# The first slot of a ring filled by a transfer of 16 partitions and one of 112, in place of one of two chunks and one of five

## The chip, the cores and the metric

The kernel runs on one core of a Trainium2 chip. Time is the device time of one execution in microseconds (us), lower is better; the figure quoted is the median of several runs. Profiles are of one execution, taken by the hardware profiler.

## What is computed

```python
out = jnp.matmul(inputs, embeddings)              # (512, 12500) x (12500, 64), float32
s = jnp.sum(inputs, axis=-1, keepdims=True)
out = jnp.where(s > 0, out / s, jnp.zeros_like(out))
```

The kernel gets the two inputs side by side and bucket by bucket: `packed` has 12,500 rows of 64 + 512 float32, 2,304 bytes a row. Row b holds the embedding of bucket b and then the 512 inputs of bucket b. All of it, 28.8 MB, has to be read once; the output is 512 x 64.

## The kernel before, in words

A chunk is 128 rows of `packed`, one to a partition. The main part of the input goes through `ring`, a buffer in SBUF of three slots of seven chunks each. `rows_of(first, 7)` gives every partition seven rows that follow one another in memory, so that one slot is filled with 128 runs of 16,128 bytes, 2,016 KB in all. The ring goes round four times (`ROUNDS`), so twelve slots are filled. Behind it come `rest` (84 rows on 84 partitions, 189 KB), `shrinking` (transfers of four, two and two chunks) and `tail` (five chunks, one by one, the last cut in two).

All loads are issued by SyncE (SP) on one DMA queue, in that order. The first fill of the three slots (L131, L133) waits for nothing. Each later fill (L137) waits until the slot's three readers have let go of it: `slot_used[s]` counts them. The readers are TensorE, which multiplies each chunk into `products` (L159), VectorE, which adds five of the seven chunks into `lane_acc` (L215), and GpSimd, which adds the other two into `pool_acc` (L282). The latter two make the row sums s. After the last chunk TensorE brings products and sums together in `by_row` (L167), VectorE and ScalarE divide, and two DMAs write the output.

Slot 0 is special in its first round only: it is filled by two transfers, which both count up `slot_loaded[0]` by 16. `landed(0, 0)` is 32, so each of the three readers waits for both of them before it begins. The sizes of the two transfers stand in `FIRST_PIECES` (L25): all 128 partitions of chunks 0 and 1, then all 128 partitions of chunks 2 to 6. With `rows_of(0, 2)` and `rows_of(256, 5)` the first has runs of 4,608 bytes and the second runs of 11,520 bytes.

Of the kernel before, what the change touches and what calls it, by code (L numbers as in the profile page):

```python
# [9 lines left out]
P = 128  # L10
# [4 lines left out]
TILES = P // DIM  # L15
TILE_ROWS = ROWS // TILES
GROUPS = ROWS // P
TILE_GROUPS = GROUPS // TILES

CHUNKS = 7
SLOTS = 3
ROUNDS = 4
FIRST_PIECES = [2, 5]  # L25
SHRINKING = [4, 2, 2]
FIRST_SHRUNK = [sum(SHRINKING[:i]) for i in range(len(SHRINKING))]
TAIL = 5
# [1 line left out]
LANES_AHEAD_OF = 3  # L30
RING_END = ROUNDS * SLOTS * CHUNKS * P
SHRINKING_END = RING_END + sum(SHRINKING) * P
TAIL_END = SHRINKING_END + TAIL * P
REST = BUCKETS - TAIL_END
assert 0 < REST <= P and GROUPS == TILES * TILE_GROUPS and sum(FIRST_PIECES) == CHUNKS


LANES = 2
# [6 lines left out]
def pairs(size):  # L45

    mine = VECTOR_CHUNKS[size]
    return [(first, min(first + LANES, mine)) for first in range(0, mine, LANES)]


def landed(slot, round):

    return (round + (len(FIRST_PIECES) if slot == 0 else 1)) * 16


RING_PAIRS = len(pairs(CHUNKS))
RING_POOL = CHUNKS - VECTOR_CHUNKS[CHUNKS]
POOL_ADDS = ROUNDS * SLOTS * RING_POOL + 1 + sum(n - VECTOR_CHUNKS[n] for n in SHRINKING)


def weighted_mean_kernel(nc, packed, out):

    def rows_of(first, chunks):

        return packed[bass.ds(first, chunks * P), :].rearrange("(p c) f -> p c f", c=chunks)

    with ExitStack() as ctx:
        def sb(name, shape, dt=F32):
            return ctx.enter_context(nc.sbuf_tensor(name, shape, dt))
# [4 lines left out]
        def sem(name):  # L74
            return ctx.enter_context(nc.semaphore(name))

        ring = sb("ring", [P, SLOTS, CHUNKS, WIDTH])
        shrinking = sb("shrinking", [P, sum(SHRINKING), WIDTH])
# [16 lines left out]
        slot_loaded = [sem(f"slot_loaded{s}") for s in range(SLOTS)]  # L95
# [28 lines left out]
        def own(half):  # L124
            return slice(TILE_GROUPS * half, TILE_GROUPS * (half + 1))

        @block.sync
        def _(sp):
            for i, n in enumerate(FIRST_PIECES):
                first = sum(FIRST_PIECES[:i])  # L130
                sp.dma_start(ring[:, 0, first:first + n], rows_of(first * P, n)).then_inc(slot_loaded[0], 16)  # L131
            for s in range(1, SLOTS):
                sp.dma_start(ring[:, s], rows_of(s * CHUNKS * P, CHUNKS)).then_inc(slot_loaded[s], 16)  # L133
            with sp.Fori(1, ROUNDS) as r:  # L134
                for s in range(SLOTS):
                    sp.wait_ge(slot_used[s], r * READERS)
                    sp.dma_start(ring[:, s],  # L137
                                 rows_of((r * SLOTS + s) * (CHUNKS * P), CHUNKS)).then_inc(slot_loaded[s], 16)
            sp.dma_start(rest[0:REST, :], packed[TAIL_END:BUCKETS, :]).then_inc(rest_loaded, 16)  # L139
            for i, n in enumerate(SHRINKING):  # L140
                first = FIRST_SHRUNK[i]
                sp.dma_start(shrinking[:, first:first + n, :],  # L142
                             rows_of(RING_END + first * P, n)).then_inc(shrinking_loaded[i], 16)
            for c in range(TAIL - 1):
                at = SHRINKING_END + c * P
                sp.dma_start(tail[:, c, 1:], packed[at:at + P, :]).then_inc(tail_loaded[c], 16)
            at = TAIL_END - P
            cut = DIM + TILE_ROWS
            sp.dma_start(tail[:, TAIL - 1, 1:1 + cut], packed[at:at + P, 0:cut]).then_inc(last_loaded[0], 16)
            sp.dma_start(tail[:, TAIL - 1, 1 + cut:], packed[at:at + P, cut:]).then_inc(last_loaded[1], 16)  # L150
            sp.wait_ge(last_divided, 1)
            sp.dma_start(out[:, own(1), :], result[:, own(1), :]).then_inc(out_stored, 16)
            sp.wait_ge(out_stored, 32)

        @block.tensor
        def _(pe):
# [28 lines left out]
            with pe.Fori(0, ROUNDS) as r:  # L185
                for s in range(SLOTS):
                    pe.wait_ge(slot_loaded[s], landed(s, r))
                    for c in range(CHUNKS):
                        mm = multiply(ring[:, s, c, :], (s * CHUNKS + c) % TILES)
                    mm.then_inc(slot_used[s], 1)  # L190
# [22 lines left out]
        def _(dve):  # L213
# [9 lines left out]
            with dve.Fori(0, ROUNDS) as r:  # L223
                for s in range(SLOTS):
                    dve.wait_ge(slot_loaded[s], landed(s, r))
                    for i, (a, b) in enumerate(pairs(CHUNKS)):
                        add(ring[:, s, a:b, DIM:], b - a, (r * SLOTS + s) * RING_PAIRS + (i + 1))
                    dve.sem_inc(slot_used[s], 1)
# [51 lines left out]
        def _(pool):  # L280
# [14 lines left out]
            with pool.Fori(0, ROUNDS) as r:  # L295
                for s in range(SLOTS):
                    pool.wait_ge(slot_loaded[s], landed(s, r))
                    for i in range(RING_POOL):
                        add(ring[:, s, CHUNKS - RING_POOL + i, DIM:], (r * SLOTS + s) * RING_POOL + (i + 1))
                    pool.sem_inc(slot_used[s], 1)  # L300
# [27 lines left out]
```

## Time and profile before

| | |
|---|---|
| median of 3 runs | 76.78 us (76.77 to 77.07) |
| the profiled execution: its time | 76.91 us |
| its span in the profile | 75.1 us |
| TensorE, VectorE, GpSimd busy | 70%, 61%, 48% of the span |
| DMA | 28.95 MB, 385 GB/s over the span |

The span runs from the first to the last instruction that the profile shows; 1.8 us of the execution lie around it. A busy share is a mean over the span, and says by itself nothing of which engine sets the time. The page of the profile cuts the span into 40 slices of 1.88 us; a digit is the busy share of a slice in tenths.

### The profile page before, as it was taken

The page shows a single profiled execution, that of the slowest core. Times are in us where ns is not written, and L with a number is a line of the kernel's source. Part 1 is how long each engine was busy: PE and PEld are TensorE (multiplying, and loading weights), DVE is VectorE, ACT ScalarE, POOL GpSimd, SP SyncE. Part 2 cuts the span into 40 slices and gives each one's busy share as a digit, 9 for nine tenths or more (in the row PEclk, how much of TensorE's full clock was granted, in tenths as well). Part 3 has the DMA queues.
Part 4 walks back from the last instruction along what each step waited for, and adds up shares of the span by engine and source line. Part 5 has one row for each costly group of instructions (what it writes and reads, how often), then busy time and mean ns, then how long its engine had stood idle before and what let it go on. Part 6 is the DMA issues. An engine that isn't in the chain of part 4 may idle for free.

```text
span 75.1 us, 923 instructions
## 1 busy us (share of the span) xinstructions
PE 52.7 (70%) x298; PEld 17.7 (24%) x298; DVE 45.6 (61%) x51; ACT 2.4 (3%) x5; POOL 35.8 (48%) x37
## 2 busy tenths in 40 slices
PE   0000899996939859399495893967939759999930
PEld 0000224312313122031130321302213123226920
DVE  4400882946919559196492883937919559879350
ACT  6000000000000000000000000000000000003020
POOL 6100752916619258094490852916619248891000
PEclk9999999999999999999999999999999999999999
DMA  1999999999999999999999999999999899999502
GB/s 17 380 401 438 429 438 429 412 447 429 429 429 429 447 412 438 438 429 421 429 429 429 421 447 429 429 421 429 412 438 429 374 346 397 417 394 391 186 0 70
DMA packets 3555, 28.95 MB, mean 385 GB/s; under 512 B 398, under 2 KB 910, under 8 KB 1890
## 3 DMA queue, kind: packets, MB, share of 16 engines
q1 hardware_dynamic: 3410, 28.87, 92.4%
q10 hardware_dynamic: 144, 0.07, 0.3%
q8 instruction: 1, 0.02, 0.1%
HBM read 28.80 MB, written 0.13 MB: 385 GB/s over the span
## 4 chain that ended last, share of the span: by engine, by line
DMA 69%; PE 20%; SPq 4%; issue 2%; DVE 1%; DVEq 0%
DMA ring<-packed_dram 49%; DMA shrinking<-packed_dram 20%; PE products L159 16%; PE by_row L167 4%; SPq L131 1%; SPq L142 1%; SPq L137 1%; SPq L133 1%; SPq L139 1%; DVE scale L253 0%; DVE result L262 0%; DVE positive L245 0%; DVE inverse L247 0%; SPq L134 0%; DVEq L252 0%
## 5 line engine op out<-in xcount | busy, mean ns | idle before, releaser
L159 PE MATMUL products<-ring 128*64 128x512 f32 x168 | 45.5, 635 | 19.2 <-DMA ring<-packed_dram 19.2
L215 DVE TENSOR_TENSOR lane_acc<-ring,lane_acc 128x1024 f32<-128x1024 f32 (+1 forms) x36 | 37.8, 1051 | 23.6 <-DMA ring<-packed_dram 22.8
L282 POOL TENSOR_TENSOR pool_acc<-ring,pool_acc 128x512 f32<-128x512 f32 x24 | 30.6, 1276 | 30.8 <-DMA ring<-packed_dram 29.9
L159 PEld LDWEIGHTS products<-ring 128*64 128x64 f32 x168 | 13.2, 144 | 50.6 <-DMA ring<-packed_dram 28.3
L215 DVE TENSOR_TENSOR lane_acc<-shrinking,lane_acc 128x1024 f32<-128x1024 f32 x3 | 3.7, 1230 | 0.8 <-DMA shrinking<-packed_dram 0.8
L159 PE MATMUL products<-shrinking 128*64 128x512 f32 x16 | 3.9, 606 | 0.1
L167 PE MATMUL by_row<-tail 128*64 128x65 f32 x80 | 2.9, 223 | 0.0
L271 ACT COPY turned_in<-products 128x256 f32<-128x256 f32 x2 | 0.6, 376 | 66.5 <-PE products L159 66.5
L167 PEld LDWEIGHTS by_row<-tail 128*64 128x64 f32 x80 | 2.7, 138 | 0.6 <-DMA tail<-packed_dram 0.5
L282 POOL TENSOR_TENSOR pool_acc<-shrinking,pool_acc 128x512 f32<-128x512 f32 x2 | 2.6, 1276 | 0.2
L159 PEld LDWEIGHTS products<-shrinking 128*64 128x64 f32 x16 | 1.0, 136 | 2.8 <-DMA shrinking<-packed_dram 2.1
L303 POOL TENSOR_TENSOR pool_acc<-rest,pool_acc 84x512 f32<-84x512 f32 x1 | 1.3, 1272 | 0.3 <-POOL pool_acc L282 0.3
L245 DVE TENSOR_SCALAR positive<-by_row 128x2 uint32<-128x2 f32 x2 | 0.3, 154 | 1.8 <-PE by_row L167 1.8
L271 ACT ACT_TABLE_LOAD x1 | 1.3, 1283 | 0.7 <-PEq L321 0.7
L219 DVE MEMSET products<- 128x512 f32 x1 | 0.5, 485 | 0.9 <-PEq L321 0.9
L159 PE MATMUL products<-rest 84*64 84x512 f32 x2 | 1.0, 592 | 0.0
L221 DVE MEMSET lane_acc<- 128x1024 f32 x1 | 0.9, 912 | 0.2 <-issue 0.2
L167 PE MATMUL by_row<-identity,turned_in 128*64 128x64 f32 x16 | 0.7, 233 | 0.0
L237 DVE TENSOR_TENSOR lane_sum<-pool_acc,lane_acc 128x512 f32<-128x512 f32 x1 | 0.7, 687 | 0.0
L240 DVE TENSOR_TENSOR lane_sum<-lane_sum,lane_acc 128x512 f32<-128x512 f32 x1 | 0.7, 686 | 0.0
L285 POOL MEMSET pool_acc<- 128x512 f32 x1 | 0.5, 524 | 0.3 <-POOLq L321 0.3
L274 ACT ACTIVATE result<-by_row,scale 128x64 f32<-128x64 f32 x2 | 0.5, 310 | 3.3 <-DVE scale L253 3.3
(16 smaller groups left out, 4.4 us busy)
## 6 DMA issues: line engine op xcount, KB each, us to landing
ring<-packed_dram SPq DMA_DIRECT2D x11, 2016.0 KB, 10.6
ring<-packed_dram SPq DMA_DIRECT2D x1, 1440.0 KB, 6.6
shrinking<-packed_dram SPq DMA_DIRECT2D x1, 1152.0 KB, 13.2
shrinking<-packed_dram SPq DMA_DIRECT2D x2, 576.0 KB, 14.8
tail<-packed_dram SPq DMA_DIRECT2D x4, 288.0 KB, 15.9
ring<-packed_dram SPq DMA_DIRECT2D x1, 576.0 KB, 3.6
rest<-packed_dram SPq DMA_DIRECT2D x1, 189.0 KB
tail<-packed_dram SPq DMA_DIRECT2D x1, 160.0 KB, 16.2
```

The lines of the kernel that those rows point to most:

```text
L131: sp.dma_start(ring[:, 0, first:first + n], rows_of(first * P, n)).then_inc(slot_loaded[0], 16)
L133: sp.dma_start(ring[:, s], rows_of(s * CHUNKS * P, CHUNKS)).then_inc(slot_loaded[s], 16)
L137: sp.dma_start(ring[:, s], rows_of((r * SLOTS + s) * (CHUNKS * P), CHUNKS)).then_inc(slot_loaded[s], 16)
L139: sp.dma_start(rest[0:REST, :], packed[TAIL_END:BUCKETS, :]).then_inc(rest_loaded, 16)
L142: sp.dma_start(shrinking[:, first:first + n, :], rows_of(RING_END + first * P, n)).then_inc(shrinking_loaded[i], 16)
L159: return nc.tensor.matmul(products[DIM * tile:DIM * (tile + 1), :], chunk[:, 0:DIM], chunk[:, DIM:], start=False, stop=False, skip_group_c ...
L167: mm = nc.tensor.matmul(groups[DIM * t:DIM * (t + 1), half, h, first:first + streamed.shape[1]], held[:, rows:rows + DIM], streamed, start ...
L215: nc.vector.tensor_tensor(lane_acc[:, 0:lanes, :], chunks, lane_acc[:, 0:lanes, :], ALU.add).then_inc(vector_added, 1)
L221: nc.vector.memset(lane_acc[:, :, :], 0.0).then_inc(sums_cleared, 1)
L271: nc.scalar.copy(turned_in[:, rows], products[:, rows]).then_inc(products_copied, 1)
L282: nc.gpsimd.tensor_tensor(pool_acc[:, :], chunk, pool_acc[:, :], ALU.add).then_inc(pool_added, 1)
L303: nc.gpsimd.tensor_tensor(pool_acc[0:REST, :], rest[0:REST, DIM:], pool_acc[0:REST, :], ALU.add).then_inc(pool_added, 1)
```

## The change

The two transfers into the first slot are cut along the partitions instead of along the chunks: the first fills partitions 0 to 15 with all seven of their rows, the second partitions 16 to 127 with all seven of theirs. Every partition thus holds the rows 7p to 7p + 6 of the slot. The count on the semaphore, the bytes and the place of the two transfers at the head of the queue are as they were.

```diff
-FIRST_PIECES = [2, 5]
+FIRST_LANES = [16, 112]
...
-    return (round + (len(FIRST_PIECES) if slot == 0 else 1)) * 16
+    return (round + (len(FIRST_LANES) if slot == 0 else 1)) * 16
...
-            for i, n in enumerate(FIRST_PIECES):
-                first = sum(FIRST_PIECES[:i])
-                sp.dma_start(ring[:, 0, first:first + n], rows_of(first * P, n)).then_inc(slot_loaded[0], 16)
+            for i, n in enumerate(FIRST_LANES):
+                lanes = slice(sum(FIRST_LANES[:i]), sum(FIRST_LANES[:i + 1]))
+                sp.dma_start(ring[lanes, 0], rows_of(0, CHUNKS)[lanes]).then_inc(slot_loaded[0], 16)
             for s in range(1, SLOTS):
                 sp.dma_start(ring[:, s], rows_of(s * CHUNKS * P, CHUNKS)).then_inc(slot_loaded[s], 16)
```

## Rows read from the trace of the kernel before

**Rows 1.** The page: DMA's busy tenths and GB/s in 40 slices.

```profile
DMA  1999999999999999999999999999999899999502
GB/s 17 380 401 438 429 438 429 412 447 429 429 429 429 447 412 438 438 429 421 429 429 429 421 447 429 429 421 429 412 438 429 374 346 397 417 394 391 186 0 70
```

**Rows 2.** The page: the chain that ended last, by engine.

```profile
DMA 69%; PE 20%; SPq 4%; issue 2%; DVE 1%; DVEq 0%
```

**Rows 3.** The timeline: the first readers of slots 0 to 3 (start, length, what).

```profile
7.80 3.22 DVE L215 TENSOR_TENSOR lane_acc<-ring,lane_acc 128x1024 f32<-128x1024 f32 x3 [5.04 <-DMA ring<-packed_dram]
...
12.62 3.22 DVE L215 TENSOR_TENSOR lane_acc<-ring,lane_acc 128x1024 f32<-128x1024 f32 x3 [1.60 <-DMA ring<-packed_dram]
...
17.46 3.23 DVE L215 TENSOR_TENSOR lane_acc<-ring,lane_acc 128x1024 f32<-128x1024 f32 x3 [1.61 <-DMA ring<-packed_dram]
17.48 3.65 PE L159 MATMUL products<-ring 128*64 128x512 f32 x14 [0.65 <-DMA ring<-packed_dram]
...
22.27 3.22 DVE L215 TENSOR_TENSOR lane_acc<-ring,lane_acc 128x1024 f32<-128x1024 f32 x3 [1.58 <-DMA ring<-packed_dram]
```

**Rows 4.** The timeline of SP's queue: the issues of the loads.

```profile
0.75 0.87 SPq L131 DMA_DIRECT2D ring<-packed_dram  x2
1.67 0.98 SPq L133 DMA_DIRECT2D ring<-packed_dram  x2
14.45 36.09 SPq L137 DMA_DIRECT2D ring<-packed_dram  x9
50.75 0.41 SPq L139 DMA_DIRECT2D rest<-packed_dram  x1
51.22 1.30 SPq L142 DMA_DIRECT2D shrinking<-packed_dram  x3
```

**Rows 5.** DMA issues: size of each, and us from issue to landing.

```profile
ring<-packed_dram SPq DMA_DIRECT2D x11, 2016.0 KB, 10.6
ring<-packed_dram SPq DMA_DIRECT2D x1, 1440.0 KB, 6.6
...
ring<-packed_dram SPq DMA_DIRECT2D x1, 576.0 KB, 3.6
rest<-packed_dram SPq DMA_DIRECT2D x1, 189.0 KB
```

**Rows 6.** Stretches: length, five engines' busy time, TensorE's clock, DMA share, GB/s.

```profile
1.83:2.50 0.67, 0.00 (x0) 0.00 (x0) 0.65 (x1) 0.19 (x1) 0.24 (x1) 1.00 0.68 206
2.50:7.40 4.90, 0.00 (x0) 0.00 (x0) 0.27 (x1) 0.00 (x0) 0.00 (x0) 1.00 1.06 436
...
22.27:27.08 4.81, 3.65 (x14) 1.05 (x14) 3.15 (x3) 0.00 (x0) 2.55 (x2) 1.00 1.00 429
53.00:59.70 6.70, 5.49 (x22) 1.43 (x18) 4.52 (x5) 0.00 (x0) 3.41 (x3) 1.00 1.00 426
60.00:62.00 2.00, 0.98 (x6) 0.41 (x8) 1.00 (x1) 0.00 (x0) 0.96 (x1) 1.00 1.06 339
62.20:63.50 1.30, 1.30 (x8) 0.43 (x6) 1.25 (x2) 0.00 (x0) 1.22 (x2) 1.00 0.96 401
63.50:66.60 3.10, 3.10 (x16) 0.91 (x14) 2.53 (x3) 0.00 (x0) 2.71 (x3) 1.00 1.01 409
```

**Rows 7.** The instructions on the ring's tile: ns least, median, most.

```profile
L131 SPq DMA_DIRECT2D ring<-packed_dram x2: 394/408/422, 0.7 to 1.2; - x2
L133 SPq DMA_DIRECT2D ring<-packed_dram x2: 424/471/518, 1.7 to 2.1; - x2
```

**Rows 8.** The chain in order of time: its last transfer and what follows.

```profile
52.09 15.25 DMA shrinking<-packed_dram
67.34 0.04 issue
67.39 1.08 PE products L159 x4
68.47 0.47 PE by_row L167 x16
68.93 0.01 issue
68.94 2.85 PE by_row L167 x87
```

More of the change, by code:

```diff
@@ L34 @@
 REST = BUCKETS - TAIL_END
-assert 0 < REST <= P and GROUPS == TILES * TILE_GROUPS and sum(FIRST_PIECES) == CHUNKS
+assert 0 < REST <= P and GROUPS == TILES * TILE_GROUPS and sum(FIRST_LANES) == P
 LANES = 2
```

## The prediction, made before the changed kernel was run

> **What bounds the kernel now.** I read the page first. The DMA line of the 40 slices stands at 9 tenths or more from the second slice to nearly the end, at about 429 GB/s [rows 1], and the chain that ended last is transfers for 69% of the span [rows 2]. No engine comes near that. The timeline says it slot by slot: VectorE begins on slots 0 to 3 at 7.80, 12.62, 17.46 and 22.27 us, and has each time sat idle until the transfer landed; TensorE needs 3.65 us for a slot and then waits as well [rows 3]. The beat of 4.81 us is the bytes alone: 2,016 KB are 2.064 MB, and 2.064 MB in 4.81 us are 429 GB/s, the rate of such a stretch [rows 6]. The refills are no limit: the first, for slot 0, goes out at 14.45 us [rows 4], when slot 2 has another 3.0 us to land (17.46), so the queue never runs dry. The last steps hang on the stream too: the last transfer of `shrinking` lands at 67.34 us and TensorE goes on at once [rows 8].
>
> So the time is when the stream starts, plus bytes over rate, plus what follows its last byte. The change touches the head of the stream only. Whatever slot 0 lands later or earlier, every later landing moves with it, because the transfers stand in one queue and nothing behind has slack to catch up on: the stream already runs at its full rate. A microsecond at the head is a microsecond at the end.
>
> **The change part by part.** *The early landing of a part* is worth nothing today and is lost at no price: all three readers wait for both transfers, and the first reader starts at 7.80 us, which is the landing of the second (issued at 1.20, 6.6 us to landing [rows 5]). That the first piece was there 3.6 us after its issue helped nobody.
>
> *The issues.* Two transfers before, two after. SP needed 394 and 422 ns for them, and 424 to 518 ns for the two of a whole slot [rows 7]; sizes from 576 KB to 2,016 KB hardly tell. If 16 rows were issued in no time, the second issue would come 0.4 us earlier. What hides this: the first transfer keeps the DMA engines at work while the second is issued (0.60 us of work at the full rate, against 0.42 us of issue). If the cover failed, the gap would be at most the 0.4 us. I cost it at nothing.
>
> *The start of the stream.* From 1.83 to 2.50 us the DMA moved 206 GB/s in place of 429 [rows 6], which loses 0.67 x (1 - 206/429) = 0.35 us; after that it ran at 436. The first transfer has 128 short runs there; sixteen long ones may get all engines going at once. Bounds: gain of 0 to 0.35 us. I take 0.35, since sixteen runs are one for each of the 16 DMA engines.
>
> *The first transfer, 16 partitions.* It has 16 runs of 16,128 bytes, 258 KB. At the stream's rate that is 4.81 x 16/128 = 0.60 us. But no row of before fills so few partitions. The lower bound is 0.60 us. For the upper bound I take that a partition may be able to take in no more than the share it takes in the stream, 16,128 bytes in 4.81 us: then the first transfer takes 4.81 us, 8 times as long. The nearest row between is `rest`, the only load that doesn't fill all partitions (84 of 128). It stands in the queue behind the last refill of the ring, whose issue ends at 14.45 + 36.09 = 50.5 us [rows 4] and which lands some 10.6 us later [rows 5], so it runs between 60 and 61 us. From 60.00 to 62.00 us the DMA moved 339 GB/s, where it moved 426 before that, and 401 and 409 in the transfers of `shrinking` behind [rows 6]; and it was as busy as ever (share 1.06), so the runs took longer, they weren't missing. The loss is 2.00 x (1 - 339/426) = 0.41 us. The 189 KB of `rest` [rows 5] are 0.194 MB, 0.45 us at 426 GB/s, so they cost (0.45 + 0.41)/0.45 = 1.9 times their share. Sixteen partitions are fewer than 84, so the stretch lies between 1.9 and 8; between ends that far apart I take the middle by ratio, the root of 1.9 x 8 = 3.9. That makes 0.60 x 3.9 = 2.34 us, 1.74 us more than at the full rate (bounds 0 and 4.21).
>
> The Trainium skill speaks against this part. Its page SBUF — State Buffer, section "Door 1: The DMA port swizzle", says that a DMA's rate depends on how many of 16 ports into SBUF its partitions reach, that partitions 0 to 15 reach four of them, and that such a load was measured at 104 GB/s. By that the first transfer takes an estimated 258 KB / 104 GB/s = 2.5 us, 1.9 us more than at the full rate, and my sum below would be 0.1 to 0.2 us higher. No run here shows a load of 16 partitions yet.
>
> *The second transfer, 112 partitions.* 4.81 x 112/128 = 4.21 us at the full rate. With the stretch of `rest` it would be 8.0 us (3.8 more). By partitions it lies nearer to the full 128, where the stretch is 1: 16 away from 128 and 28 from 84. On a straight line between the two the stretch is 1 + 0.9 x 16/44 = 1.33, and the price 4.21 x 0.33 = 1.39 us (bounds 0 and 3.8).
>
> *Behind them.* Slots 1 and 2 are issued at 1.67 and 2.1 us [rows 4], long before their turn, so they follow without a gap. The readers of slot 0 start later by the same amount, and so does the refill at 14.45; the 3.0 us of cover under it moves along with it.
>
> Sum: -0.35 + 1.74 + 1.39 = +2.78 us. The profiled execution took 76.91 us (span 75.1 and 1.8 around it), 0.13 above the median; 76.78 + 2.78 = 79.56, so I say 79.6 us. Slot 0's readers would start at 7.80 + 2.78 = 10.6 us.
>
> **The rivals.**
>
> *A: both transfers are stretched*, the forecast. With the bounds of the two terms it reaches from +1.9 to +4.7 us: 78.7 to 81.5. For it speaks that `rest` pays twice its share with 84 of 128 partitions.
>
> *B: only the first transfer is stretched.* With 112 of 128 partitions the second may come close to what every other slot does, and an engine that finishes its part early goes on to slot 1 without harm. Then +1.74 - 0.35 = +1.39: 78.2 us, with a room of 77.6 to 78.7. Against it: one slow run anywhere in the transfer holds up the landing of the slot, and of every slot behind it.
>
> *C: not slower.* The dip at 60 us may belong to the change from runs of 16,128 bytes to ones of 9,216 and 2,304, and not to the 84 partitions; the rows can't part the two, since both begin there. What speaks against it is that the next stretches, with runs just as short, are at 401 and 409 again. Then the 16 DMA engines each carry one run of the first and seven of the second transfer at their full pace, and only the start is better: 76.78 - 0.35 = 76.4 us. It decides as soon as the first transfer takes less than 0.60 + 0.35 = 0.95 us. The Trainium skill's page DMA: Bandwidth & Descriptors, section "Rules for kernel authors", says that two transfers to disjoint parts of the partitions are spread over the same 16 engines and run one after the other; taken alone, that would make this cut neither better nor worse. That no transfer here runs beside another agrees with the steady 429 GB/s [rows 6].
>
> *D: worse by far.* The bounds added up: +4.21 + 3.8 = 8.0 us, 84.8; or the 16 rows don't go to 16 engines but to few of them, and then the queue stands behind the long one. Nothing in the rows speaks for so much, but they don't exclude it. It counts from 81.5 up.
>
> **How the numbers follow.** I give A 0.58, B 0.22, C 0.13, D 0.07. The likeliest is A with 79.6 us, its own range 78.7 to 81.5. Leaving out C and D, 0.20 together, the range is 77.6 to 81.5. About 0.5%, 0.4 us, is what a measurement of this kernel tells from no change. A, B and D are slower: 0.87. C sits at 76.4, on the edge of that band: half of it or a little more is within (0.07), the other part faster (0.06).
>
> **What would show it.** In the changed kernel's profile: VectorE's first add on slot 0 (L215) near 10.6 us instead of 7.80; the second and third slice at a fraction of 429 GB/s with a DMA share near 1; the 252 KB transfer landing nearly as late after its issue as the 576 KB one did (3.6), where C would have it land about a microsecond sooner. Then a beat of 4.81 us from slot 0 to slot 1 and on, unchanged, and a tail behind the last transfer of the same length. B would show in a landing of the second transfer some 4.2 to 4.4 us behind that of the first; A in 5.5 or more. The prediction is wrong if slot 0's readers start at 8 us or earlier; it is wrong in its step on the stream if they start late and the later beats are shorter than 4.81 us, so that something is given back.

## The result, and the profile after

The changed kernel takes 80.72 us (median of 4 runs, 80.45 to 82.23) against 76.80 us before. Its ratio to the kernel before is 1.049, 95% interval 1.046 to 1.052; one disturbed run of the four, 82.23 us, is left out of it. The profiled execution took 80.46 us with a span of 78.6 us, 3.55 us more than the profiled execution before. The forecast was 79.6 us, range 77.6 to 81.5; by the two medians the change cost 3.9 us, where 2.8 were forecast.

From the page, the two lines of DMA. A slice is now 1.96 us.

```profile
DMA  4998999999999999999999999999999999999602
GB/s 107 156 263 263 263 361 410 402 443 468 394 402 452 460 402 402 460 443 402 402 476 427 402 402 484 419 402 419 476 410 402 435 347 396 408 396 391 218 0 67
```

The DMA is nearly as busy as before from the second slice on, but in the second to fifth slice it moves 156 to 263 GB/s, where [rows 1] had 380 to 438. From the seventh slice on the two lines look like those of before. Stretches of the same execution, columns as in [rows 6]:

```profile
1.83:2.50 0.67, 0.00 (x0) 0.00 (x0) 0.65 (x1) 0.19 (x1) 0.24 (x1) 1.00 1.17 265
2.50:4.50 2.00, 0.00 (x0) 0.00 (x0) 0.27 (x1) 0.00 (x0) 0.00 (x0) 1.00 0.85 129
4.50:11.25 6.75, 0.00 (x0) 0.00 (x0) 0.00 (x0) 0.00 (x0) 0.00 (x0) 1.00 1.04 301
11.50:16.30 4.80, 4.76 (x14) 1.42 (x14) 3.15 (x3) 0.00 (x0) 2.53 (x2) 1.00 1.01 430
```

As soon as slot 1 has its turn, the rate is 430. The timeline of VectorE's first reads of slots 0 to 3, to be held against [rows 3]:

```profile
11.52 3.22 DVE L216 TENSOR_TENSOR lane_acc<-ring,lane_acc 128x1024 f32<-128x1024 f32 x3 [8.75 <-DMA ring<-packed_dram]
16.33 3.22 DVE L216 TENSOR_TENSOR lane_acc<-ring,lane_acc 128x1024 f32<-128x1024 f32 x3 [1.59 <-DMA ring<-packed_dram]
21.16 3.22 DVE L216 TENSOR_TENSOR lane_acc<-ring,lane_acc 128x1024 f32<-128x1024 f32 x3 [1.60 <-DMA ring<-packed_dram]
25.98 3.22 DVE L216 TENSOR_TENSOR lane_acc<-ring,lane_acc 128x1024 f32<-128x1024 f32 x3 [1.60 <-DMA ring<-packed_dram]
```

Slot 0 is 3.72 us late (11.52 against 7.80). The beats behind it are 4.81, 4.83 and 4.82 us, as before. The two transfers, by the issues (size, us to landing; compare [rows 5]):

```profile
ring<-packed_dram SPq DMA_DIRECT2D x1, 1764.0 KB, 10.3
...
ring<-packed_dram SPq DMA_DIRECT2D x1, 252.0 KB, 4.0
```

Issued at 0.75 and 1.20 us (the 252 KB first), they landed at 4.75 and 11.50 us. The second thus took 6.75 us for 1.806 MB, which is 4.21 us at the stream's rate. The chain in order of time, near its start and its end:

```profile
0.75 0.40 SPq L132
1.15 0.06 issue
1.20 0.41 SPq L132
...
71.92 0.46 PE by_row L168 x16
72.39 0.01 issue
72.40 2.85 PE by_row L168 x87
```

SP took as long for 16 rows as for 112 (0.40 and 0.41 us). The last matmuls begin at 72.40 us in place of 68.94 [rows 8], 3.46 us later: of the 3.72 us, 0.26 are given back on the way.

### The profile page after: what moved, and what is told of

It reads as the page before. It is cut to its first block, busy times and chain, and to the rows that moved or that the text cites. A ratio compares the mean times of both kernels' runs of the same rounds, so it can differ in the third digit from the quotient of the medians.

```text
span 78.6 us, 923 instructions
## 1 busy us (share of the span) xinstructions
PE 52.1 (66%) x298; PEld 18.3 (23%) x298; DVE 45.6 (58%) x51; ACT 2.4 (3%) x5; POOL 35.8 (46%) x37
## 4 chain that ended last, share of the span: by engine, by line
DMA 65%; PE 27%; SPq 2%; DVE 1%; issue 1%; DVEq 0%
DMA ring<-packed_dram 65%; PE products L160 23%; PE by_row L168 4%; SPq L132 1%; SPq L134 1%; DVE scale L254 0%; DVE result L263 0%; SPq L138 0%; DVE positive L246 0%; DVE inverse L248 0%; DVEq L253 0%; DVEq L245 0%
## 5 line engine op out<-in xcount | busy, mean ns | idle before, releaser
L160 PE MATMUL products<-ring 128*64 128x512 f32 x168 | 44.9, 620 | 23.4 <-DMA ring<-packed_dram 23.4
L168 PEld LDWEIGHTS by_row<-identity,turned_in 128*64 128x64 f32 x16 | 0.6, 136 | 0.1
```

Of the source, the lines that this page charges most:

```text
L160: return nc.tensor.matmul(products[DIM * tile:DIM * (tile + 1), :], chunk[:, 0:DIM], chunk[:, DIM:], start=False, stop=False, skip_group_c ...
L168: mm = nc.tensor.matmul(groups[DIM * t:DIM * (t + 1), half, h, first:first + streamed.shape[1]], held[:, rows:rows + DIM], streamed, start ...
```

## The experiments

**1. One transfer instead of two.** In `before`:

```diff
-FIRST_PIECES = [2, 5]
+FIRST_PIECES = [7]
```

> Slot 0 filled by one transfer of all 128 partitions, runs of 16,128 bytes as in the changed kernel, but not cut along the partitions. Theory 'few partitions' (what costs is that a transfer fills only a part of the partitions): slot 0's readers start near 7.8 to 8.1 us, the time is 76.7 to 77.2 us. Rival 'long runs at the start' (what costs is that the stream begins with runs of 16,128 bytes): the readers start near 11.5 us as in the changed kernel, the time is near 80.5 us.

Measured: 78.24 to 82.93 us in four uneven runs, against 76.85 before, and neither theory's numbers. The profile is of the longest, 82.93 us. In it slot 0's readers began at 8.82 us, 1.0 us later than before, and later beats were as long as 6.53 us (18.45 to 24.98). From 17 to 19 us, near the first refills, the DMA had a share of 0.89 and 315 GB/s. So long runs at the start cost something, but 1.0 us and not 3.7. The long later beats can't be counted as the price of this edit, since the shortest run lost only 1.4 us in all; experiment 8 comes back to them.

**2. Halves.** In the changed kernel:

```diff
-FIRST_LANES = [16, 112]
+FIRST_LANES = [64, 64]
```

> The cut along the partitions at 64 and 64 in place of 16 and 112. Theory 'few partitions, by their number alone': on the straight line through the 84 partitions (1.9 times) and 128 (1) a transfer of 64 is stretched 2.3 times, so the slot takes 4.81 x 2.3 = 11.1 us and slot 0's readers start 6.3 us later than before, near 14 us; the time is near 83 us. Theory 'clash by place' (rows in flight at one time hinder each other where their partitions lie close together): the stretch is one for both halves, of a size that the rows of before don't give; a slot slower than that of the changed kernel, 11.5 us, speaks for either. Rival 'the price is that of the 16 rows alone': the halves cost little, the readers start under 9 us. The Trainium skill's page SBUF, section Door 1, says that 64 adjacent partitions reach 8 of 16 ports; by that the stretch is an estimated 2, the readers start near 12.6 us and the time is near 81.6 us.

Measured: 83.41 us (one run). Its stretches at the head and its first read of slot 0:

```profile
2.00:7.00 5.00, 0.00 (x0) 0.00 (x0) 0.77 (x1) 0.02 (x1) 0.22 (x1) 1.00 1.07 239
7.00:12.00 5.00, 0.00 (x0) 0.00 (x0) 0.00 (x0) 0.00 (x0) 0.00 (x0) 1.00 1.05 226
```

```profile
12.98 3.22 DVE L216 TENSOR_TENSOR lane_acc<-ring,lane_acc 128x1024 f32<-128x1024 f32 x3 [10.21 <-DMA ring<-packed_dram]
```

A slot in two halves is dearer still, 5.2 us late, with both halves at about half the stream's rate. So the price isn't that of 16 rows alone. The time is 6.6 us longer than before; most of what isn't slot 0 lies in a beat of 5.70 us ahead of slot 3 (22.45 to 28.15) and a last one of 5.60. By the Trainium skill's page SBUF — State Buffer, section "Door 1: The DMA port swizzle", each of these halves reaches 8 of 16 ports, so half the rate and readers near an estimated 12.6 us. The trace says 12.98.

**3. Loads of 16 partitions, and of 112, in mid-stream.** In `before`, with the refills written out instead of looped over:

```diff
+PROBES = {(1, 1): ('probe_low', 0, 16, 1), (2, 0): ('probe_eighth', 0, 128, 8), (2, 2): ('probe_spread', 32, 96, 4), (3, 1): ('probe_upper', 16, 128, 1)}
...
                     sp.wait_ge(slot_used[s], r * READERS)
+                    if (r, s) in PROBES:
+                        name, a, z, step = PROBES[r, s]
+                        lanes = slice(a, z, step)
+                        sp.dma_start(probes[r, s][lanes], rows_of(0, CHUNKS)[lanes]).then_inc(probed, 16)
```

> The kernel before, with four more loads put into the stream, each into a buffer that nobody reads and each ahead of one ring refill, so that the beat from one slot's landing to the next, 4.81 us, grows by the time of the load. Three of them fill 16 partitions with runs of 16,128 bytes (0.60 us at the full rate): partitions 0 to 15; every eighth partition of 128; every fourth partition from 32 to 92. The last fills partitions 16 to 127 (4.21 us at the full rate). Theory 'by number alone': all three of 16 cost the same, about 2.3 us each. Theory 'clash by place': the first costs most (about 2.3), the second less, the third least, near 0.6 us. Theory 'it is the head of the stream': all three cost about 0.6 us, the fourth 4.2. For the fourth the landings of the changed kernel say 6.8 us if it is the same in mid-stream. The Trainium skill's page SBUF, section Door 1, gives 4, 8 and 16 ports for the three sets; by that they take an estimated 2.4, 1.2 and 0.6 us.

Measured (one run, 89.95 us): the stretches in which each load ran, in the order of the list:

```profile
21.50:26.00 4.50, 2.48 (x12) 0.91 (x13) 2.46 (x2) 0.00 (x0) 2.37 (x2) 1.00 0.96 186
34.25:36.75 2.50, 1.29 (x6) 0.48 (x8) 1.28 (x2) 0.00 (x0) 1.27 (x1) 1.00 0.96 290
50.00:52.50 2.50, 1.02 (x6) 0.46 (x8) 1.05 (x1) 0.00 (x0) 1.00 (x1) 1.00 1.00 426
55.25:63.75 8.50, 3.65 (x14) 1.05 (x14) 3.15 (x3) 0.00 (x0) 2.55 (x2) 0.96 1.00 275
```

I take what is lost as length x (1 - GB/s / 429): 2.55 us for partitions 0 to 15, 0.81 for every eighth, 0.02 for every fourth from 32 to 92, 3.05 for 16 to 127. Three loads of the same size and number of partitions lose 2.55, 0.81 and nothing. "By number alone" falls, and so does "it is the head of the stream". The beat ahead of the every-fourth load, 4.81 us (41.22 to 46.03), says that the stream in this one run went at its usual rate. By the page of the Trainium skill named in experiment 2 the three sets reach 4, 8 and 16 ports, and by its ports they would lose an estimated 1.8, 0.6 and 0 us; the order agrees, and the first measured loss is larger.

**4. Larger loads in mid-stream.** The same with other partitions:

```diff
+PROBES = {(1, 1): ('probe_lower', 0, 112, 1), (2, 0): ('probe_half', 0, 64, 1), (2, 2): ('probe_84', 0, 84, 1), (3, 1): ('probe_all', 0, 128, 1)}
```

> As the last, with loads of partitions 0 to 111, 0 to 63, 0 to 83, and all 128, in this order in the stream; at the full rate 4.21, 2.41, 3.16 and 4.81 us. All theories of few partitions: the last costs 4.8 us, its full rate, the first three more than theirs. 'By number alone': stretches of 1.3, 2.3 and 1.9 (5.6, 5.5 and 6.0 us). 'Clash by place': 0 to 111 is as dear as 16 to 127 in the run beside this, 0 to 63 is dearer for its bytes than 0 to 111. 'Head of the stream': 4.2, 2.4, 3.2. By the 8 ports that the Trainium skill's page SBUF, section Door 1, gives to partitions 0 to 63, the second takes an estimated 4.8 us.

Measured (one run, 101.47 us), in the order of the list:

```profile
21.75:29.25 7.50, 3.65 (x14) 1.05 (x14) 3.15 (x3) 0.00 (x0) 2.56 (x2) 1.00 0.98 284
37.75:44.75 7.00, 5.32 (x20) 2.31 (x16) 3.15 (x3) 0.00 (x0) 2.55 (x2) 0.88 0.99 230
53.00:61.25 8.25, 5.50 (x22) 1.38 (x18) 3.15 (x3) 0.00 (x0) 2.56 (x2) 0.99 1.00 248
72.00:80.00 8.00, 3.06 (x12) 0.81 (x8) 1.81 (x2) 0.00 (x0) 1.28 (x1) 1.00 1.02 435
```

Lost: 2.53 us for 112 partitions, 3.25 for 64, 3.48 for 84, none for all 128. Over their bytes' 4.21, 2.41 and 3.16 us that is a stretch of 1.6, 2.3 and 2.1. As "clash by place" had it, 0 to 111 is about as dear as 16 to 127 in the run before (2.53 and 3.05), and 0 to 63 is dearer for its bytes. But these three don't lie far from the line by number either, which gave 1.3, 2.3 and 1.9.

**5. Rows read or partitions written; 64 and 64.**

```diff
+PROBES = {(1, 1): ('probe_low', slice(0, 16), slice(32, 96, 4)), (2, 0): ('probe_spread', slice(32, 96, 4), slice(0, 16)), (2, 2): ('probe_half', slice(0, 64), slice(0, 64)), (3, 1): ('probe_middle', slice(32, 96), slice(32, 96))}
...
+                        name, lanes, rows = PROBES[r, s]
+                        sp.dma_start(probes[r, s][lanes], rows_of(0, CHUNKS)[rows]).then_inc(probed, 16)
```

> Four extra loads in mid-stream as before, into buffers that nobody reads. The cheap and the dear load of 16 differed in two things, the partitions written and the rows of the input read. Here they are crossed: the first reads every fourth 16,128-byte run of those from 32 to 92 and writes partitions 0 to 15; the second reads runs 0 to 15 and writes every fourth partition from 32 to 92. Theory 'where it is written': the first is dear (DMA rate near 120 to 150 GB/s for two to four us, some 2.5 us lost), the second costs its 0.60 us and loses nothing. Rival 'where it is read': the reverse. The third and the fourth are both 64 neighbouring partitions, 0 to 63 and 32 to 95, with as many bytes (2.41 us at the full rate). Theory 'number of partitions': both lose the same, some 3 us as partitions 0 to 63 lost in the run before. Theory 'where it is written': the two may differ. The Trainium skill's page SBUF, section Door 1, gives 8 of the 16 ports to partitions 0 to 63, and its formula gives all 16 to partitions 32 to 95; by that the fourth loses nothing.

Measured (one run, 89.45 us), in the order of the list:

```profile
21.50:26.00 4.50, 2.04 (x6) 0.77 (x8) 2.02 (x2) 0.00 (x0) 1.93 (x2) 0.73 0.94 194
34.00:38.00 4.00, 2.83 (x14) 0.93 (x14) 2.60 (x3) 0.00 (x0) 2.54 (x2) 1.00 1.00 427
44.25:51.50 7.25, 5.14 (x15) 1.44 (x14) 3.15 (x3) 0.00 (x0) 2.55 (x2) 0.76 1.00 242
61.00:68.00 7.00, 4.76 (x18) 1.40 (x15) 3.15 (x3) 0.00 (x0) 2.55 (x2) 0.99 1.03 440
```

Partitions 0 to 15 lose 2.47 us from other rows as well; the spread partitions lose nothing with the rows of the dear load. For these loads of 16, what is read doesn't matter, what is written does. And two loads of 64 neighbouring partitions differ altogether: 0 to 63 lose 3.16 us, 32 to 95 nothing. The landings say the same: VectorE's reads of the slots around the last load stand 7.20 us apart, which is 4.81 and the 2.41 us of its bytes:

```profile
61.12 3.22 DVE L222 TENSOR_TENSOR lane_acc<-ring,lane_acc 128x1024 f32<-128x1024 f32 x3 [1.61 <-DMA ring<-packed_dram]
68.32 3.22 DVE L222 TENSOR_TENSOR lane_acc<-ring,lane_acc 128x1024 f32<-128x1024 f32 x3 [3.99 <-DMA ring<-packed_dram]
```

This settles "by number alone": it is the place.

**6. The cut at the second slot instead of the first.** In `before`:

```diff
-            for s in range(1, SLOTS):
+            for lanes in (slice(0, 16), slice(16, P)):
+                sp.dma_start(ring[lanes, 1], rows_of(CHUNKS * P, CHUNKS)[lanes]).then_inc(slot_loaded[1], 16)
+            for s in range(2, SLOTS):
```

> The kernel before, with slot 0 filled by two and five chunks as it was, and slot 1's first fill cut at 16 and 112 partitions in its place. Theory 'the price is that of the two transfers wherever they stand': 3.5 to 5.6 us are lost (3.5 as in the changed kernel; 5.6 = 2.54 + 3.05 as the two loads lost in mid-stream), the time is 80.3 to 82.4 us. Rival 'most of it is the start of the stream with long runs': under 1.5 us lost, the time is under 78.3 us.

Measured: 81.47 us, 1.058 of before (1.052 to 1.064). The first reads of slots 0 to 2:

```profile
8.59 3.22 DVE L217 TENSOR_TENSOR lane_acc<-ring,lane_acc 128x1024 f32<-128x1024 f32 x3 [5.82 <-DMA ring<-packed_dram]
17.43 3.22 DVE L217 TENSOR_TENSOR lane_acc<-ring,lane_acc 128x1024 f32<-128x1024 f32 x3 [5.62 <-DMA ring<-packed_dram]
22.24 3.22 DVE L217 TENSOR_TENSOR lane_acc<-ring,lane_acc 128x1024 f32<-128x1024 f32 x3 [1.59 <-DMA ring<-packed_dram]
```

Slot 1 is 4.81 us late (17.43 against 12.62 [rows 3]), more than slot 0 was in the changed kernel. So the two transfers have their price wherever they stand, if not the same one. Their issues (size, us to landing):

```profile
ring<-packed_dram SPq DMA_DIRECT2D x1, 1764.0 KB, 15.3
...
ring<-packed_dram SPq DMA_DIRECT2D x1, 252.0 KB, 9.3
```

Issued at 1.67 us, the 252 KB landed at 10.97, which is 3.17 us behind slot 0's landing in the kernel before for 0.60 us of bytes: 2.6 us lost, as in mid-stream. The other 112 partitions lost the remaining 2.2. Even slot 0, which is filled as before, is 0.8 us late, and only what stands behind it differs. Experiment 3 agrees: the beat ahead of its load of partitions 0 to 15 was 6.11 us (17.39 to 23.50). So a load of these 16 also delays the landing of the load ahead of it.

**7. The 84 odd rows on all partitions.** In `before`:

```diff
-            sp.dma_start(rest[0:REST, :], packed[TAIL_END:BUCKETS, :]).then_inc(rest_loaded, 16)
+            sp.dma_start(rest[:, :], packed[0:P, :]).then_inc(rest_loaded, 16)
```

with all later rows of the input moved up by 84.

> The kernel before, with the 84 odd rows taken from the head of the input in place of its end and loaded as 128 rows on all partitions, 44 of them unused (0.29 MB for 0.19). Theory 'the dip at 60 us comes from the 84 partitions': the 0.41 to 0.47 us lost there vanish, 0.24 us of bytes come in, the time is 0.15 to 0.25 us less, near 76.6 us. Rival 'it comes from the shorter runs': the dip stays, the time grows by 0.24 us, near 77.1 us.

Measured: 77.07 us, ratio 1.002 (0.999 to 1.004). The dip is gone:

```profile
60.00:62.00 2.00, 0.92 (x6) 0.35 (x8) 0.94 (x1) 0.00 (x0) 0.90 (x1) 1.00 1.01 407
```

407 GB/s where [rows 6] had 339, with the same short runs behind it. So the dip was the 84 partitions'. The time didn't fall: the 0.24 us of further bytes use up half of the gain, and in the profile slot 0's readers began at 7.93 in place of 7.80 us, which may be the other addresses or the scatter between profiles.

**8. One transfer, four slots.** Experiment 1 with

```diff
-SLOTS = 3
-ROUNDS = 4
+SLOTS = 4
+ROUNDS = 3
```

> Slot 0 filled by one transfer of all 128 partitions, as in the first experiment, but with a ring of four slots that goes round three times. Theory: what made the first experiment slow and uneven behind its first slot was that refills came when the queue was empty (the DMA's share fell to 0.83 near 18 us); then with a slot more in the queue the share stays near 1, the beats are all 4.81 us and only the start's loss is left, 1.1 us against 0.3: near 77.6 us, and even. Rival: the loss has nothing to do with the refills, the time stays near 78 to 82 us and uneven.

Measured: 78.41 us, 1.019 (1.012 to 1.025). First reads of slots 0 to 2 and 11:

```profile
8.79 3.22 DVE L215 TENSOR_TENSOR lane_acc<-ring,lane_acc 128x1024 f32<-128x1024 f32 x3 [6.01 <-DMA ring<-packed_dram]
13.60 3.22 DVE L215 TENSOR_TENSOR lane_acc<-ring,lane_acc 128x1024 f32<-128x1024 f32 x3 [1.59 <-DMA ring<-packed_dram]
18.43 3.22 DVE L215 TENSOR_TENSOR lane_acc<-ring,lane_acc 128x1024 f32<-128x1024 f32 x3 [1.61 <-DMA ring<-packed_dram]
...
62.47 3.22 DVE L215 TENSOR_TENSOR lane_acc<-ring,lane_acc 128x1024 f32<-128x1024 f32 x3 [2.25 <-DMA ring<-packed_dram]
```

The beats are even now, 4.81 to 4.83 us up to the last. That agrees with late refills behind the long beats of experiment 1, but doesn't show them: the shortest run there took 78.24 us with three slots. What stays is 1.0 us at the start (8.79 against 7.80) and, more than expected, a last beat of 5.46 us, in the neighbourhood of the 84-row load. In the kernel before it was 5.00:

```profile
56.00 3.22 DVE L215 TENSOR_TENSOR lane_acc<-ring,lane_acc 128x1024 f32<-128x1024 f32 x3 [1.60 <-DMA ring<-packed_dram]
61.00 3.22 DVE L215 TENSOR_TENSOR lane_acc<-ring,lane_acc 128x1024 f32<-128x1024 f32 x3 [1.77 <-DMA ring<-packed_dram]
```

The 1.0 and the 0.46 make 1.5 us, the time's difference. This last beat was 5.44 to 5.60 us in experiments 2, 9 and 10 as well, but 4.95 in the changed kernel, 4.99 in experiment 6, and 4.83 without the 84-row load (experiments 7 and 11). Why the load costs more in some of these kernels was not tried.

**9. Both cuts.** In `before`:

```diff
+                for lanes in (slice(0, 16), slice(16, P)):
+                    sp.dma_start(ring[lanes, 0, first:first + n],
+                                 rows_of(first * P, n)[lanes]).then_inc(slot_loaded[0], 16)
```

in the loop over the pieces of two and five chunks.

> Slot 0 cut both ways: chunks 0 and 1 on partitions 0 to 15, then on 16 to 127, then chunks 2 to 6 on 0 to 15 and on 16 to 127, four transfers with the short runs of the kernel before at the head. It parts what the changed kernel's 3.7 us are made of. Theory: 1.0 us of them come from runs of 16,128 bytes at the start (slot 0's readers began at 8.79 in the uncut transfer and 7.80 before), 2.7 from the cut along the partitions; then the readers start near 10.5 us and the time is near 79.6 us. Rival: the cut alone makes up all of it and hides the start; then the readers start near 11.5 us and the time is near 80.6 us or more, as four transfers lose as the two did.

Measured: 81.91 us, 1.064 (1.060 to 1.067); the first read of slot 0:

```profile
12.85 3.22 DVE L217 TENSOR_TENSOR lane_acc<-ring,lane_acc 128x1024 f32<-128x1024 f32 x3 [10.08 <-DMA ring<-packed_dram]
```

Slot 0 is 5.05 us late, more than either theory had it. Short runs at the head save nothing: four transfers cost more than two. My split of the 3.7 us into 1.0 and 2.7 falls; the 1.0 us that long runs cost an uncut slot can't simply be taken off.

**10. One chunk and six.** `FIRST_PIECES = [1, 6]` in `before`.

> The kernel before with slot 0 cut into one chunk and six instead of two and five. Theory 'the shorter the first runs, the less is lost at the start': 2,304 bytes lose a little less than 4,608 did (0.29 us), up to 0.2 us less: 76.6 to 76.9 us. Rival: the first piece is too short to cover the second's issue (0.15 us of bytes a DMA engine against 0.42 us of issue) and the time is 77.0 to 77.3 us.

Measured: 77.63 us, 1.009 (1.006 to 1.013), with slot 0's readers at 8.22 us:

```profile
8.22 3.22 DVE L215 TENSOR_TENSOR lane_acc<-ring,lane_acc 128x1024 f32<-128x1024 f32 x3 [5.45 <-DMA ring<-packed_dram]
```

Slower, even beyond the rival's range, and not for its reason. One chunk is 0.295 MB, 0.69 us of the stream and not 0.15, longer than the 0.42 us of issue. The 288 KB landed 2.9 us after their issue, about as much sooner than the 576 KB [rows 5] as they have fewer bytes; the 0.4 us at the head were lost in the six chunks behind. Another 0.4 is the last beat, 5.44 us. By the head, two and five is the better of these two cuts.

**11. The odd rows from between.** As experiment 7, but the 128 rows are `packed[RING_END:RING_END + P, :]`, so that the ring's addresses stay.

> The 84 odd rows are loaded as 128 rows on all partitions as before, but they are now taken from the place between the ring's rows and those of the later loads, so the ring reads the addresses that it read in the kernel before. Theory: the start is that of before (0.29 us lost in place of the 0.55 of the last try), the 0.47 us at 60 us vanish and 0.24 us of bytes come in: 0.15 to 0.3 us less than before, 76.5 to 76.7 us. Rival: the gain is lost behind the stream, where the last steps wait for other things; the time is within 0.1 us of before.

Measured: 76.84 us, ratio 0.9988 (0.9974 to 1.0001). The dip is gone here as well:

```profile
60.00:62.00 2.00, 1.19 (x6) 0.49 (x8) 1.21 (x1) 0.00 (x0) 1.16 (x1) 1.00 1.04 417
```

The rival's time came out, within what can be told from no change. Its reason didn't: in the profile the last matmuls began at 68.77 us, 0.17 sooner than before [rows 8]. No version beat the kernel before beyond its interval.

## Why the prediction came out as it did

**What bounds the kernel** held. The beats behind slot 0 didn't change, and 3.72 us at the head are 3.46 us at the last matmuls. "A microsecond at the head is a microsecond at the end" was 0.26 us too strict. Up to the last ring slot 0.06 came back (61.00 to 64.66), between there and VectorE's last add on `shrinking` 0.20 (67.43 to 70.89); why, I didn't trace. The first refill moved by 2.55 us only (14.45 to 17.00), not by the whole delay as I had it, which cost nothing.

**The issues at nothing** held: 0.40 and 0.41 us.

**The start, -0.35 us,** isn't borne out. In the first 0.67 us the DMA did move more (265 against 206 GB/s), but 129 in the 2 us behind that. And where long runs start the stream on all partitions, slot 0 came 1.0 us later and not sooner (experiments 1 and 8). The changed kernel's profile can't part this term from the next.

**The first transfer, +1.74,** is to be judged together with the start: the two made +1.39. The 576 KB of before landed at 4.35 us; 252 KB, with the same start and 429 GB/s, would have landed 0.77 us sooner, at 3.58. They landed at 4.75, which is +1.17, give or take the 0.1 us to which landings are printed. The sum was 0.2 us too high, and that it came so near is partly luck. The stretch of 3.9 was a middle between 1.9 and 8; where the load of 16 can be seen alone, in mid-stream, it was 5.2 (2.55 us lost on 0.60), and no run shows a gain at the start.

**The second transfer, +1.39,** is the step that failed, in its size and in the rule behind it. It took 6.75 us for 4.21 us of bytes: +2.54, a stretch of 1.60 where the straight line gave 1.33. This 1.15 us, less the 0.2 above, is the whole of the miss at the head (3.72 against 2.78). The error lies in what I drew the line over. The number of partitions isn't what sets the stretch: 64 partitions take 2.3 times their bytes' time or no more than that time, by where they lie (experiment 5). The two points that I had, 84 and 128, say nothing of what lies between them. The slot is cut into partitions 16 to 127, and a load of just these costs 1.7 times its share in mid-stream as well (experiment 3).

**The mechanism** held for the partitions of this change and not as the rule by which I priced it. The loads of 16 and 112 alone lose 2.55 and 3.05 us in mid-stream; but 16 spread partitions, and 32 to 95, lose nothing. That a load of few partitions takes longer than its bytes is thus true by place, not by number. The sum of the two, 5.6 us, is more than the 3.7 at the head or the 4.8 at the second slot. At the second slot the 16 cost what they do in mid-stream and the 112 less (2.2); why two in a row cost less than two apart stays open.

What makes a place dear is not shown. Experiments 3 and 5 show that the written partitions decide; that rows in flight clash where their partitions lie close together is a reading of this. Which DMA engine writes which partition is not seen in any trace here. By the Trainium skill's port formula partitions 32 to 95 reach all 16 ports and 0 to 63 eight, and both agree with the traces. By the same formula 16 to 127 and 0 to 111 reach all 16 ports too, and here the traces disagree: 3.05 and 2.53 us lost. So the second transfer, which missed most, is not explained by a count of ports.

The rule of the Trainium skill's page DMA: Bandwidth & Descriptors, section "Rules for kernel authors", cited at rival C, advises one transfer over all partitions in place of two halves. Experiment 2 agrees, as its halves lost 5.2 us; my reading that the two run one after the other at no price fails. So does "no transfer here runs beside another": in experiment 6 a load delayed the one ahead of it by 0.8 us.

**The rivals.** B falls, since the second transfer carries most of the price: it landed 6.75 us behind the first, where 5.5 or more was to show A. A's own range, +1.9 to +4.7 us, doesn't follow from its terms: their bounds, as stated, add up to -0.35 to +8.0. That the result lies in it is no test of the sum. C falls: the dip at 60 us, which it laid to shorter runs, vanishes when the same rows are loaded on all partitions (experiments 7 and 11). D's time was not reached.

## What to carry to other kernels

Where the DMA sets the time, cut a transfer along what a partition holds, not along the partitions: a part of the partitions can take twice its bytes' time or more with the DMA's busy share still at 1 (239 GB/s at 1.07 in experiment 2), so look at GB/s, not at the share. If a load must fill only some partitions, their place counts, not their number: here 32 to 95 ran at full rate and 0 to 63 at less than half. A price read off one odd load should be measured by itself, put into the stream ahead of a beat that is known, before a line is drawn through it.

## What the runs showed of the hardware that was not expected

Of three cuts by chunks of the first load into an empty queue the middle one was the best at the head. Slot 0's readers began at 7.80 us with two and five chunks, at 8.22 with one and six, at 8.79 to 8.82 with all seven in one, in one profile each of four kernels. Three further profiles with two and five (experiments 3 to 5) gave 7.61 to 7.77. Neither the longest nor the shortest first runs were best, and why was not tried.

A load of partitions 0 to 15 hurts its neighbours. In mid-stream it cost 0.60 + 2.55 = 3.15 us for 258 KB, 82 GB/s, and in experiment 6 it made the slot ahead of it 0.8 us late. 64 neighbouring partitions loaded at the stream's full rate when they were 32 to 95 (440 GB/s), and at less than half of it when they were 0 to 63.
